# Graph layer with residual and layer norm: norm groups of four pairs, x scaled in place on ScalarE, four more tiles summed wholly in the end

## The edit

Norm groups hold four pairs where they held two, with the last four pairs in groups of 2, 1 and 1: six groups where there were nine. ScalarE multiplies x by the root of the degree in place (nine pairs of tiles during the stream, six after it, the last one in the ending), and VectorE adds a pair's two tiles in one operation instead of two with a multiplication. Tiles 24 to 27 have no stage during the stream any more and are summed wholly in the end; seven of their eight gathers of the first two segments stay in the stream, one becomes a late gather (41 late ones where there were 40). The wholly summed tiles, now 24 to 31, come after eight tiles of the order instead of sixteen. The diagonals of the ending are made on ScalarE instead of VectorE, the spread matrices built ahead are eight stages instead of twelve, and the check of the lists on TensorE comes four stages later.

```diff
-S_AHEAD = 12
-FULL_AT = 16
+S_AHEAD = 8
+FULL_FROM = 24
+X_EARLY = 9
+FULL_AT = 8
...
-    todo = {R: [0, 1] for R in range(0, TILES, 2)}
+    todo = {R: [0, 1] for R in range(0, FULL_FROM, 2)}
...
-    full = [R + v for R, left in todo.items() if left for v in range(2)]
-    rest = [R for R in range(TILES) if R not in full]
+    full = list(range(FULL_FROM, TILES))
+    rest = list(range(FULL_FROM))
     ends = rest[:FULL_AT] + full + rest[FULL_AT:]
-    lasts = {R: (*todo[R // 2 * 2], NS - 1) for R in ends}
-    late = [(R, s) for R in ends for s in lasts[R]]
+    lasts = {R: tuple(range(NS)) if R in full else (NS - 1,) for R in ends}
+    ahead = [(R, s) for R in full[:BATCH] for s in range(NS - 1)]
+    order[TILES - 2], order[TILES - 1] = ahead[:BATCH], ahead[BATCH:-1]
+    late = [(R, s) for R in ends for s in lasts[R] if (R, s) not in ahead]
+    late.insert(2, ahead[-1])
...
-    GROUPS_END = [(2 * q, 2 * q + 1) for q in range(TILES // 4 - 1)] + [(TILES // 2 - 2,), (TILES // 2 - 1,)]
+    GROUPS_END = [(0, 1, 2, 3), (4, 5, 6, 7), (8, 9, 10, 11), (12, 13), (14,), (15,)]
...
+            def scale_x(m):
+                act.wait_ge(root_ok, m + 1)
+                for t in (2 * m, 2 * m + 1):
+                    nc.scalar.activation(x_all[:, t, :], x_all[:, t, :], ACT.Copy,
+                                         scale=root[:, t:t + 1]).then_inc(xs_ok, 1)
...
+                if t % 2 == 0 and 0 <= t // 2 - 3 < X_EARLY:
+                    scale_x(t // 2 - 3)
                 for R, _ in visits_of(t - 3):
...
+            for k in firsts[EARLY_DIAGS:EARLY_DIAGS + BATCH]:
+                make_diag(k)
+            for m in range(X_EARLY, PAIRS - 1):
+                scale_x(m)
             act.wait_ge(find_ok, TILES)
...
                 sums_out(k)
+                if k == 1:
+                    for m in firsts[EARLY_DIAGS + BATCH:]:
+                        make_diag(m)
+                    scale_x(PAIRS - 1)
...
-                    if k < N_EARLY:
-                        pe.wait_ge(diag_ok, first_no[k] + 1)
-                    else:
-                        pe.wait_ge(end_diag, first_no[k] - EARLY_DIAGS + 1)
+                    pe.wait_ge(diag_ok, first_no[k] + 1)
...
             for t in range(TILES):
-                if t == TILES - 1:
-                    gather(*GATHERS[t][0])
                 if t % 2 == 1:
                     degrees(t // 2)
-                for R, s in GATHERS[t][t == TILES - 1:]:
+                for R, s in GATHERS[t]:
                     gather(R, s)
...
-            dve.wait_ge(root_ok, PAIRS)
-            for g in range(BATCHES):
-                dve.wait_ge(x_ld[g], 16)
-            for k in firsts[EARLY_DIAGS:]:
-                n, R = first_no[k], stage_segs[k][0]
-                dve.wait_ge(y_ps, firsts[n - DIAGS] + 1)
-                nc.vector.tensor_scalar(diag[:, n % DIAGS, :], ident[:, :], root[:, R:R + 1], None,
-                                        ALU.mult).then_inc(end_diag, 1)
...
-                for v in range(2):
-                    R = ENDS[2 * k + v]
-                    i = nc.vector.scalar_tensor_tensor(z_pair(k, v, 1), x_all[:, R, :], root[:, R:R + 1],
-                                                       z_pair(k, v, 1), ALU.mult, ALU.add)
-                then(i)
+                R = ENDS[2 * k]
+                dve.wait_ge(xs_ok, R + 2)
+                then(nc.vector.tensor_tensor(zk, x_all[:, R:R + 2, :].rearrange("p t n -> p (t n)"), zk, ALU.add))
```

More of the change, by code:

```diff
@@ L57, in make_plan @@
         visits.append(seen)
-    full = [R + v for R, left in todo.items() if left for v in range(2)]
-    rest = [R for R in range(TILES) if R not in full]
+    assert not any(todo.values()) and not order[TILES - 2] and not order[TILES - 1]
+    full = list(range(FULL_FROM, TILES))
+    rest = list(range(FULL_FROM))
     ends = rest[:FULL_AT] + full + rest[FULL_AT:]
-    lasts = {R: (*todo[R // 2 * 2], NS - 1) for R in ends}
-    late = [(R, s) for R in ends for s in lasts[R]]
+    lasts = {R: tuple(range(NS)) if R in full else (NS - 1,) for R in ends}
[3 more added lines that the diff above has]
+    late.insert(2, ahead[-1])
     return order, late, visits, ends, lasts
@@ L160, in sparse_path @@
     sum_ok, find_ok = sem("sum_ok"), sem("find_ok")
-    parts_ok, two_ok, end_diag = sem("parts_ok"), sem("two_ok"), sem("end_diag")
+    parts_ok, two_ok = sem("parts_ok"), sem("two_ok")
     deg_ok, pow_ok = sem("deg_ok"), sem("pow_ok")
-    xT_ps, xT_ok, h_ps, g_ok = sem("xT_ps"), sem("xT_ok"), sem("h_ps"), sem("g_ok")
+    xT_ps, xT_ok, h_ps, g_ok, xs_ok = sem("xT_ps"), sem("xT_ok"), sem("h_ps"), sem("g_ok"), sem("xs_ok")
     count_ok, start_ps, pay_ok, steps_ps = sem("count_ok"), sem("start_ps"), sem("pay_ok"), sem("steps_ps")
@@ L450, in _ @@
                     stage += 1
-            pe.wait_ge(bad_ok, 1)
-            nc.tensor.matmul(list_bank[:, 0:1], ones[:, :], marks[:, 2:3], start=True, stop=True).then_inc(bad_ps, 1)
             while stage < len(stage_segs):
@@ L455, in _ @@
                 stage += 1
+                if stage == N_EARLY + 4:
+                    pe.wait_ge(bad_ok, 1)
+                    nc.tensor.matmul(list_bank[:, 0:1], ones[:, :], marks[:, 2:3], start=True, stop=True).then_inc(bad_ps, 1)
         @block.gpsimd
```

## What the kernel has to compute

```
A = adj + eye(4096);  deg = A.sum(axis=1);  dinv = rsqrt(deg)
A = A * dinv[:, None] * dinv[None, :]
h = concat(x[:2048] @ weightr, x[2048:] @ weightd)     # 4096 x 256
out = leaky_relu(A @ h + bias, 0.01)
result = layernorm(x + out)                            # rows of 256
```

## The kernel as it stood

| | before |
|---|---|
| median of 3 runs | 293.1 us (293.01 to 293.93) |
| the profiled execution | 293.74 us, span 292.2 us |
| PE busy | 172.5 us (59%) |
| VectorE (DVE) busy | 246.3 us (84%) |
| ScalarE (ACT) busy | 190.2 us (65%) |
| GpSimd (POOL) busy | 120.9 us (41%) |
| DMA | 93.18 MB, mean 319 GB/s |

### Its profile

One profiled execution on the slowest core, in us unless ns is written; L12 is line 12 of the kernel. 1 busy time (PEld: TensorE's weight loads), 2 busy tenths in 40 slices (PEclk: granted clock), 3 DMA queues, 4 the chain that ended last, 5 costly groups with the idle time before them and its releaser, 6 DMA issues.

```text
span 292.2 us, 3101 instructions
## 1 busy us (share of the span) xinstructions
PE 172.5 (59%) x722; PEld 133.1 (46%) x722; DVE 246.3 (84%) x571; ACT 190.2 (65%) x251; POOL 120.9 (41%) x166
## 2 busy tenths in 40 slices
PE   1415426246063998609607995969697867677400
PEld 0314314234053887408505874858475544456300
DVE  0798499979979989996997999799966999997970
ACT  2556877768677878976986568789842444345450
POOL 6001101101153730610424785757878777776000
PEclk9987575675575899557966997979999999997955
DMA  6999999999999999999999999998533365656231
GB/s 227 399 420 419 412 417 420 408 421 418 399 424 409 405 404 415 415 391 425 419 365 411 408 404 401 410 397 341 153 90 107 94 174 167 179 172 176 88 108 41
DMA packets 32331, 93.18 MB, mean 319 GB/s; under 512 B 4019, under 2 KB 16950, under 8 KB 32310
## 3 DMA queue, kind: packets, MB, share of 16 engines
q1 hardware_dynamic: 23094, 76.16, 65.2%
q0 software_dynamic: 4608, 12.59, 14.1%
q10 hardware_dynamic: 4608, 4.20, 4.2%
HBM read 84.54 MB, written 8.39 MB: 318 GB/s over the span
## 4 chain that ended last, share of the span: by engine, by line
DMA 46%; issue 14%; DVE 13%; ACT 8%; POOL 7%; PE 6%; SPq 2%; ACTq 1%; POOLq 0%
DMA s_raw<-in_adj_dram 35%; DMA s_ring<-rows,s_lane_idx 11%; DVE s_found L565 7%; ACT s_junk L305 6%; POOL s_ring L504 6%; PE s_bank L429 3%; PE s_bank L381 3%; SPq L238 2%; DVE s_raw L674 1%; DVE s_raw L671 1%; ACTq L278 1%; ACT s_acc L272 1%; PE s_bank L417 1%; DVE s_stats L678 1%; ACT s_raw L335 1%
## 5 line engine op out<-in xcount | busy, mean ns | idle before, releaser
L565 DVE FIND_INDEX8 s_found<-s_ones,s_raw 128x8 uint32<-128x1416 f32 (+1 forms) x96 | 150.7, 1582 | 0.0
L305 ACT ACTIVATE s_junk<-s_raw 128x4120 bf16<-128x4120 f32 x31 | 112.8, 3638 | 39.9 <-DMA s_raw<-in_adj_dram 39.8
L504 POOL DMA_INDIRECT s_ring<-rows,s_lane_idx x96 | 95.1, 990 | 31.0 <-issue 22.2
L381 PE MATMUL s_bank<-s_weights,s_x_cols 128*128 128x256 f32 x128 | 50.5, 563 | 65.9 <-ACT s_x_cols L265 44.4
L381 PEld LDWEIGHTS s_bank<-s_weights,s_x_cols 128*128 128x128 f32 x128 | 35.1, 286 | 75.7 <-issue 63.9
L429 PE MATMUL s_bank<-s_ring,s_spread 128*128 128x256 f32 x192 | 61.4, 408 | 13.8 <-DMA s_ring<-rows,s_lane_idx 13.4
L417 PE MATMUL s_bank<-s_acc,s_ident 128*128 128x256 f32 x160 | 51.6, 406 | 6.0 <-ACT s_acc L321 6.0
L512 POOL TENSOR_SCALAR s_deg<-s_sums 128x2 f32<-128x2 f32 x15 | 4.3, 290 | 114.0 <-ACT s_junk L305 114.0
L429 PEld LDWEIGHTS s_bank<-s_ring,s_spread 128*128 128x128 f32 x192 | 35.3, 198 | 30.1 <-issue 14.6
L417 PEld LDWEIGHTS s_bank<-s_acc,s_ident 128*128 128x128 f32 x160 | 31.4, 203 | 10.6 <-ACT s_acc L321 6.5
L335 ACT ACTIVATE s_raw<-s_raw,s_stats 128x256 f32<-128x256 f32 x32 | 16.7, 589 | 13.4 <-DVE s_stats L697 13.4
(11 more groups left out here) (73 smaller groups left out, 137.6 us busy)
## 6 DMA issues: line engine op xcount, KB each, us to landing
s_raw<-in_adj_dram SPq DMA_DIRECT2D x64, 704.0 KB, 11.8
s_raw<-in_adj_dram SPq DMA_DIRECT2D x32, 640.0 KB, 9.6
s_x_all<-in_x_dram SPq DMA_DIRECT2D x8, 512.0 KB, 11.1
rows<-s_acc ACTq DMA_DIRECT2D x32, 128.0 KB, 7.1
out_dram<-s_raw SPq DMA_DIRECT2D x16, 256.0 KB, 2.3
s_ring<-rows,s_lane_idx POOLq DMA_INDIRECT x96, 4.7
s_weights<-in_L_gnn_weightr_dram SPq DMA_DIRECT2D x1, 256.0 KB, 8.4
s_weights<-in_L_gnn_weightd_dram SPq DMA_DIRECT2D x1, 256.0 KB, 14.3
```

Of the source, the lines that this page charges most:

```text
L305: nc.scalar.activation(junk[:, :], raw[:, t % RAW, :], ACT.Abs, accum_out=sums[:, t:t + 1]).then_inc(sum_ok, 1)
L381: i = nc.tensor.matmul(h_banks[m % 2][:, v * C:(v + 1) * C], x_cols[:, m % 2, v * KC + k, :], weights[:, side, k, :], start=(k == 0), stop ...
L504: nc.gpsimd.indirect_dma_start(rows, None, tables[s], bass.IndirectOffsetOnAxis(ap=lane_idx[:, R * NS + s:R * NS + s + 1], axis=0)).then_i ...
L565: return nc.vector.max_index(found[:, t // BATCH % 2, t % BATCH, s, :], ones[:, 0:K], seg_cols(t, s, K))
```

## On the chip

Run time went up by 1.1%.

The changed kernel took 297.77 us (median of four runs, 295.27 to 298.8) against 293.51 us for the kernel before (four runs, 293.01 to 295.46): ratio 1.0112, with a 95% interval of 1.0075 to 1.0150, so it is slower by about 1.1%, 3.3 us (the medians lie 4.3 us apart). The profiled execution took 295.27 us, the shortest of the four; its span is 293.8 us. The trace of the kernel before is of an execution of 293.74 us, so the two traces show only 1.5 us of the loss.

The account below looks back on a forecast made before the run. The prediction took VectorE and the row gathers to share the path after the adjacency stream. An earlier, shorter last pair gave 0.6 us, with filled waits 1.2 us in all: 291.9 us, between 289.4 and 294.2.

Parts of the forecast that it names:

- the forecast's sum: Ending: pair 7 near 253.2, then 25 us, last pair at 278.2 and 0.25 us shorter; with filled waits 1.2 us gained.
- a gain there: End of the stream: two diagonals leave ScalarE ahead of the last row sums, so pair 7 starts 0.69 us earlier.
- A second term: Ending: from the start of pair 7's last gather, the 25th late one, to VectorE, 4.3 us as in the kernel before.
- the sum was right: Ending, VectorE: eight pairs of 2.54 us, group arithmetic 2.6 and eight spread matrices 2, 25 us before the last pair.
- The addition of 512 columns: VectorE, each pair: one addition at 0.68 us replaces two residual operations of 0.48 us, 0.25 us less per pair.
- 4 us off VectorE's work: Ending: shorter pairs and fewer norm groups, less twelve more spread matrices, save about 4 us, mostly not collected because gathers hold VectorE.
- The strongest way to the other side: Ending: pair 7's rows 2 us later, x scaling holding up ScalarE's early sums, 294.6 us; slower in all had chance 0.22.

## Afterwards

### Why the prediction was wrong

The change made the kernel slower by 1.1% (ratio 1.0112; medians 297.77 us and 293.51); forecast was 291.9 us, between 289.4 and 294.2.

**The main cause is the scaling of x on ScalarE during the stream, a term that the forecast's sum left out.** Put alone into the kernel before, the nine scalings of a pair of tiles made it slower by 0.87% (0.56 to 1.18%), about 2.5 us. The changed kernel without them was at 1.0061 instead of 1.0112, though these two intervals overlap; with the old plan (the order of the tiles as before the change), leaving them out took the ratio from 1.0151 to 0.9995, and there the intervals are far apart. It is not the whole: without the scaling the changed kernel is still 0.61% slower (0.23 to 0.99%), and the forecast was 0.4% faster. The profile of the kernel before invites the omission: ScalarE waits 39.9 us ahead of its row sums over the stream, nearly all of it for DMA, and eighteen operations of 0.5 us seem to fit. But the scalings come after even tiles, and in the kernel before the row sum that follows, of an odd tile, had no wait ahead of it in four of the nine places. One of these starts at 101.17 us in the kernel before and at 102.39 in the changed one, with 0.89 us of scaling right before it. ScalarE's total wait for the adjacency between 60 and 212 us does fall, from 24.8 to 15.7 us; the idle time was used, and still the stream got longer.

How the stream loses time is read from the traces; no run tested a single step of it. A buffer is loaded again when both ScalarE's row sum and VectorE's search of its columns are done. Mostly VectorE is the later one: between 60 and 212 us the load queue waited 96.6 us for VectorE in the changed kernel and 5.5 for ScalarE (98.1 and 4.1 in the kernel before). So a late ScalarE first holds up others: with the scaling alone, TensorE, which waits for a copy by ScalarE, starts a step at 57.16 instead of 56.56, VectorE, which waits for TensorE, goes on at 60.99 instead of 60.29, and the load that waits for VectorE's search starts at 76.18 instead of 75.49. From 60 to 85 us all waits of the load queue were for VectorE, and there the loads bring 407 to 414 GB/s in the three kernels without the scaling and 382 to 403 in the five with it. Later a row sum is at times the last itself: for one tile VectorE's search ends at 105.1 in both, the row sum at 104.9 without and at 106.7 with the scaling alone, and the load starts at 105.16 and 106.72. In all five kernels with the scaling ScalarE is the last there, by 0.97 to 2.68 us, and in the three without it is not, or by 0.02 us. Some of it is made up again: the row sum after the one at 102.39 starts only 0.1 us later in the changed kernel than in the one before. How much is lost in the end varies from run to run: the last row sums start 4.5 us later than in the kernel before in the trace with the old plan and the scaling, but 0.6 us later in that of the changed kernel, the fastest of its four executions, and this is only 0.1 us later than in its trace without the scaling.

The forecast had even booked a gain there, 0.7 us for two diagonals that leave ScalarE ahead of the last row sums. The gain is real: without the scaling, the last row sums start at 207.89 with the new plan, where these diagonals are gone, and at 208.59 with the old one, and the row sum of the tile before starts alike in both (201.44 and 201.48). It is smaller than the loss.

**A second term was too small: from pair 7's last gather to VectorE the forecast had 4.3 us, and it took 6.0.** After that the sum was right: from pair 7 on the forecast had 25 us to the start of the last pair, and the trace has 24.8. The addition of 512 columns, put at 0.68 us, takes 0.70. But pair 7 was to reach VectorE at 253.2 and came at 255.84. Its last gather, the 25th late one, starts at 249.85, 1.0 us later than forecast, since the stream ended late instead of early. From there to VectorE the 4.3 us were read off one pair of the kernel before. Of the 1.7 us more, 0.5 are on the row of the last matmul: it took 1.16 us, with TensorE's granted clock at 0.56 in that microsecond and 1.00 in the one before, where one at full clock takes 0.67. The rest passed before the rows were there: the matmul started 4.2 us after the gather, where it was about 3 in the kernel before; why is open. Without the scaling in the stream the changed kernel had the clock at 1.00 there, and it still took 5.4 us, with pair 7 at 254.86.

**The forecast had taken 4 us off VectorE's work and said that most of it would not be collected, and that held.** VectorE is busy 6.1 us less over the span, and waits 11.7 us for pairs, 4.8 of them at pair 7 (3.4 us for all pairs in the kernel before). With the wholly summed tiles at pairs 8 to 11 instead of 4 to 7 it waited at pair 11, and the time, at 1.0101, was no different. With the old plan and no scaling in the stream, the shorter work of VectorE brought nothing that could be measured, 0.9995.

**That the new plan costs too is likely and not shown.** The forecast took it as what limits the gain, not as a loss. Without the scaling in the stream, the new plan is at 1.0061 (1.0023 to 1.0099) and the old one, with the rest of the change, at 0.9995 (0.9962 to 1.0028), intervals that just touch. With the scaling the order is the other way, 1.0112 and 1.0151, and the intervals overlap. The traces speak for a cost in the ending: from the start of the last row sums to that of the last pair it is 72.6 and 71.9 us with the new plan, 70.7 with the new one where the wholly summed tiles come after sixteen tiles, 69.3 and 69.1 with the old one and the rest of the change, 71.1 in the kernel before. With the new plan and no scaling, pair 7 starts at 254.86 and eight more pairs follow, 24.9 us to the start of the last; with the old plan the last pair that VectorE waits long for is pair 9, at 259.48, and 18.2 us follow. These kernels also differ in the grouping of the last pairs.

The strongest way to the other side was put at 294.6 us: rows of pair 7 late by 2 us, and ScalarE late for the ending's first copies. Pair 7 was late by 2.6 us. The scaling did its harm elsewhere, in the stream.

Open: what TensorE's low clock at the start of the ending costs, since the matmuls that were to keep it up ran past the idle stretch and held the first pair back; why the stream lost 4.5 us in one trace and 0.6 in another with the same scalings; what the three slower executions of the changed kernel (up to 298.8 us) lost beyond the traced one, at 295.27; and whether the two costs add up, 0.87% and 0.61% against 1.12% measured, which the intervals allow.

### What to carry to other kernels

An engine's idle time counts only where it lies: before putting work into "free" time, look at the operation right behind the place, ask whether that one had a wait, and ask which other engines wait for this one. Here the late starts went from ScalarE through TensorE and VectorE to the loads, and the stream made up only a part of what it lost. Work taken off an engine that waits for its turn's data is worth only what lies behind its last long wait, so look at what an order of the items leaves behind that wait.

### What the hardware showed beyond that

A scaling of 256 columns with the factor from a column of the root took ScalarE 497 ns in the stream (18 of them). The Trainium skill, "ScalarE: Activation LUTs", section "What ACT_TABLE_LOAD costs", gives about 280 ns + 0.833 ns a column for an operation whose bias is such an operand, which makes an estimate of 493 ns for 256 columns; here it is the scale, and the trace agrees. By that rule more than half of the time is fixed, and the two scalings of a pair of tiles each pay it, since each tile has its own factors.

The granted clock of TensorE was 0.50 (1.2 GHz) after 8.8 us without work, and the ending's first matmuls of gathered rows took 1.06 to 1.19 us where later ones took 0.59 to 0.70.
